# Decoder layer: order of the last joins' steps, and when routing's first rows are scaled and summed

**Profiler page.** How to read it: one execution, slowest core, us unless ns; L and a number is a source line. 1 busy time by engine, 2 the same in 40 slices (tenths; PEclk the granted TensorE clock), 3 DMA queues, 4 the chain that set the end, 5 groups by cost and what they waited for, 6 DMA issues and landing times.

```text
span 1161.4 us, 30371 instructions
## 1 busy us (share of the span) xinstructions
PE 1093.6 (94%) x12606; PEld 518.9 (45%) x12606; DVE 855.7 (74%) x1997; ACT 721.7 (62%) x835; POOL 145.7 (13%) x253
## 2 busy tenths in 40 slices
PE   4787999999999999999999999999999999878997
PEld 2443433332432333544454455555554553457554
DVE  4888566387778888889788889788887892268621
ACT  0345567887687877677776887677885779520111
POOL 3025125112111011000001000010000000000222
PEclk9898999999999999999999999999999999999999
DMA  5113407832011000103231301111102100088596
GB/s 170 32 36 97 118 17 132 182 46 75 16 39 46 16 16 4 52 27 89 77 105 59 95 16 30 53 48 31 30 5 68 30 17 3 19 282 226 192 349 166
DMA packets 79241, 90.24 MB, mean 78 GB/s; under 512 B 16016, under 2 KB 71632, under 8 KB 79104
## 3 DMA queue, kind: packets, MB, share of 16 engines
q1 hardware_dynamic: 73200, 79.91, 23.9%
q10 hardware_dynamic: 4368, 6.29, 1.8%
q0 software_dynamic: 1536, 2.10, 1.0%
HBM read 73.36 MB, written 14.91 MB: 76 GB/s over the span
## 4 chain that ended last, share of the span: by engine, by line
PE 83%; DVE 9%; issue 3%; ACT 3%; POOL 1%; DMA 1%; ACTq 0%; DVEq 0%
PE po L1795 25%; PE g L1903 16%; PE scores L1771 15%; PE scores L1775 6%; PE g L1888 3%; PE g L1848 2%; PE g L2000 2%; PE g L2024 2%; ACT probs L1202 2%; PE g L1878 1%; PE g L1838 1%; DVE mx L1473 1%; PE g L1894 1%; PE g L1882 1%; PE scores L1804 1%
## 5 line engine op out<-in xcount | busy, mean ns | idle before, releaser
L1202 ACT ACTIVATE probs<-scores 128x1024 f32<-128x1024 f32 (+2 forms) x736 | 676.9, 968 | 234.9 <-PE scores L1771 131.3
L1473 DVE TENSOR_REDUCE mx<-g 128x1 f32<-128x400 f32 (+1 forms) x1024 | 526.1, 568 | 81.9 <-PE g L1903 72.1
L1903 PE MATMUL g<-cross_region,even_region 96*32 96x400 bf16 (+1 forms) x4096 | 307.3, 336 | 0.4
L1771 PE MATMUL scores<-even_region,cross_region 99*32 99x512 bf16 (+1 forms) x3264 | 254.3, 379 | 2.5 <-ACT probs L1202 2.5
L1795 PE MATMUL po<-probs,cross_region 128*32 128x512 f32 (+1 forms) x1664 | 225.0, 594 | 0.8 <-ACT probs L1202 0.8
L1903 PEld LDWEIGHTS g<-cross_region,even_region 96*32 96x32 bf16 x4096 | 121.4, 95 | 182.3 <-DVE mx L1473 79.3
L1795 PE MATMUL po<-probs,self_region 128*32 128x512 f32 (+3 forms) x1280 | 150.2, 543 | 5.6 <-POOL probs L1065 5.0
L1771 PEld LDWEIGHTS scores<-even_region,cross_region 99*32 99x32 bf16 (+1 forms) x3264 | 99.7, 96 | 97.1 <-issue 42.7
L1775 PE MATMUL scores<-self_region 36*128 36x512 bf16 (+3 forms) x640 | 103.5, 356 | 7.6 <-ACT probs L1202 7.3
L1065 POOL TENSOR_SCALAR_AFFINE_SELECT probs<-probs 128x256 f32<-128x256 f32 x128 | 60.8, 484 | 269.5 <-ACT probs L1202 268.6
L1032 POOL TENSOR_TENSOR rstd<-mv,half 128x1 f32<-128x1 f32 x48 | 26.6, 555 | 516.4 <-DVE mv L1281 516.2
(11 more groups left out here) (295 smaller groups left out, 870.2 us busy)
## 6 DMA issues: line engine op xcount, KB each, us to landing
cross_region<-in_w SPq DMA_DIRECT2D x16, 1024.0 KB, 12.8
even_region<-xq_d SPq DMA_DIRECT2D x192, 64.0 KB, 2.3
self_region<-in_w ACTq DMA_DIRECT2D x6, 1024.0 KB, 6.6
self_region<-in_w SPq DMA_DIRECT2D x6, 1024.0 KB, 13.0
cross_region<-xk_d SPq DMA_DIRECT2D x24, 200.1 KB, 8.3
xb<-in_x SPq DMA_DIRECT2D x32, 128.0 KB, 2.8
xb<-x_d SPq DMA_DIRECT2D x32, 128.0 KB, 2.2
probs<-in_w SPq DMA_DIRECT2D x4, 1024.0 KB, 13.3
```

The source lines that it names most:

```text
L1202: act.activation(probs[0:rows, s % 4, :, off:], ps[s % 2][0:rows, :, off:], ACT.Exp, scale=LSCALE if QUADS[n][0] == "self" else 1.0).then_ ...
L1473: dve.reduce_max(mx[:, k % 2, b, h, c:c + 1], g[:, 0:n_keys], AX_X).then_inc(g_free, 1)
L1771: mm = pe.matmul(ps[s % 2][c:c + n_keys, a, :], k_cross[0:NS * DH + 3, h, i * P + c:i * P + c + n_keys], rhs, start=True, stop=True)
L1903: mm = pe.matmul(g[q:q + 32, 0:n_keys], q_max[k % 2][0:NS * DH, h, b * P + q:b * P + q + 32], k_cross[0:NS * DH, 4 * (k % 4) + h, start:st ...
```

**Timings so far.**

| | us |
|---|---|
| median of three runs (lowest, highest) | 1168.75 (1164.27, 1169.23) |
| profiled execution: its own time, its span | 1163.39, 1161.4 |
| busy: TensorE, VectorE, ScalarE | 1093.6, 855.7, 721.7 |
| last exponential of attention ends (timeline) | 1000.98 |
| last gate's logits are copied (timeline) | 1023.26 to 1023.43 |
| routing's first steps: scale, row maximum, subtraction, exponential (timeline) | 0.35, 0.42, 0.43, 0.42 |
| stretch 960 to 966: TensorE, VectorE, ScalarE busy | 6.00, 4.76, 4.95 |
| stretch 966 to 976: TensorE, VectorE, ScalarE busy | 9.11, 0.27, 9.40 |
| stretch 1008 to 1023.5: TensorE, VectorE, ScalarE busy | 8.99, 7.21, 3.31 |

**Task.**

```python
x = x + _L0_attn_ref(_layernorm(x), ...)
x = x + _L0_xattn_ref(_layernorm(x), ctx, ctx, Wq, Wk, Wv, Wo, bo)   # ends in out @ Wo.T + bo
x = x + _L0_ffn_ref(_layernorm(x), gate_query, log_temp, w1, b1, w2, b2)

# inside the ffn
gate_logits = einsum('bnd,ed->ben', x, gate_query)
t = gate_logits / exp(log_temp)
for _ in range(6):                       # sinkhorn
    t = t - logsumexp(t, axis=-2)        # over the 16 experts
    t = t - logsumexp(t, axis=-1)        # over the 2048 tokens
affinity = exp(t)
gates, idx = top_k(affinity, 64)         # 64 tokens for each expert
# gather, w1, gelu, w2, scatter-add into x
```

**Change tried.** It has two parts. In the last tile's joins the list now has `out_proj` of one block ahead of `x_turn` of the block before it, and each `gate` one round later. And the scaling, row maximum and subtraction of routing's first twelve blocks (three tiles), their exponential and their sum are put at three places amid the last tile's cross-attention: VectorE's scaling at eight quads, ScalarE's exponential at four quads, ahead of the last quad of the third group of heads, and VectorE's sum at that quad. After the last gate only the last four blocks are left for these steps.

```diff
--- before.py
+++ after.py
@@ -117,10 +117,11 @@
                 one, two, three = (use[n - d] if 0 <= n - d < len(use) else None for d in range(3))
                 s += [("a_turn", kind, *two)] if two else []
                 s += [("o_turn", kind, *one)] if one else []
-                s += [("norm", kind, *three), ("x_turn", kind, *three)] if three else []
+                s += [("norm", kind, *three)] if three else []
                 s += [("out_proj", kind, *two)] if two else []
-                s += [("gate", three[0])] if three else []
-            return s
+                s += [("x_turn", kind, *three)] if three else []
+                s += [("gate", use[n - 3][0])] if n >= 3 else []
+            return s + [("gate", use[-1][0])]
         for n in range(len(use) + (4 if kind == "cross" else 1)):
             if 0 <= n - 1 < len(use):
                 s += [("a_turn", kind, *use[n - 1])]
@@ -771,6 +772,10 @@
             rows = min(P, S - i * P) if kind == "cross" else P
             return off, rows
 
+
+        n_rows = last_in["cross", NT - 1, 2]
+        rows_scale, rows_exp, rows_sum = (("scores", n, 0) for n in (n_rows - 8, n_rows - 4, n_rows))
+
         ctx_splits = sum(1 for s in splits if s[0] == "ctx_k")
         ctx_parts = [-(-ctx_splits // 2), ctx_splits // 2]
         ctx_users = [g_at(s) for s in PLAN if s[0] in ("ctx_k", "ctx_v")]
@@ -1199,6 +1204,9 @@
                     if s >= 4:
 
                         act.wait_ge(pv_done, (s - 4) // 2 + 1)
+                    if step == rows_exp:
+                        act.wait_ge(sink_ready, 1)
+                        act.activation(affin[:, 0:TB - BPT, :], sink[:, 0:TB - BPT, :], ACT.Exp).then_inc(sink_act, 1)
                     act.activation(probs[0:rows, s % 4, :, off:], ps[s % 2][0:rows, :, off:], ACT.Exp,
                                    scale=LSCALE if QUADS[n][0] == "self" else 1.0).then_inc(exp_done, 1)
                 elif step[0] == "o_evac":
@@ -1218,9 +1226,9 @@
                         act.wait_ge(pv_done, last_quad["self", NT - 1] + 1)
                     load_w1(act, step[1])
                     load_w2(act, step[1])
-            act.wait_ge(sink_ready, 1)
-            act.activation(affin[:, :, :], sink[:, :, :], ACT.Exp).then_inc(sink_act, 1)
             act.wait_ge(sink_ready, 2)
+            act.activation(affin[:, TB - BPT:, :], sink[:, TB - BPT:, :], ACT.Exp).then_inc(sink_act, 1)
+            act.wait_ge(sink_ready, 3)
             act.activation(tmp16[:, 3, :], tmp16[:, 2, :], ACT.Ln).then_inc(sink_act, 1)
             act.wait_ge(g_free, TF["col_back"])
             act.activation(affin[:, :, :], sink[:, :, :], ACT.Exp).then_inc(sink_act, 1)
@@ -1312,10 +1320,30 @@
             dve.memset(slotted.rearrange("p s n c -> p (s n) c")[:, :, NS * NC:64], 0.0).then_inc(v_ones, 1)
             dve.wait_ge(s_w["bv"], 16 * DK)
             dve.tensor_copy(attn_t[:, :, :], bv_col.unsqueeze(2).broadcast_to((P, DK, P))).then_inc(bias_col, 1)
+            row, col = tmp16[:, 0, :], tmp16[:, 1, :]
+
+            def scale_rows(first, last):
+
+                blocks = slice(first, last)
+                wait_freed(dve, *[("gate", b) for b in range(first, last)])
+                link(dve.tensor_scalar(sink[:, blocks, :], logits[:, blocks, :], temp[:, 0:1], None, ALU.mult))
+                link(dve.reduce_max(row[:, blocks], sink[:, blocks, :], AX_X))
+                dve.tensor_tensor(sink[:, blocks, :], sink[:, blocks, :],
+                                  row[:, blocks].unsqueeze(2).broadcast_to((P, last - first, E)),
+                                  ALU.subtract).then_inc(sink_ready, 1)
+
             for step in PLAN:
                 kind = step[0]
                 if step in G_USE and BY[step] == "ACT" and kind not in ("ctx_k", "x_query"):
                     continue
+                if step == rows_scale:
+                    dve.wait_ge(temp_ready, 1)
+                    link(dve.reciprocal(temp[:, 0:1], temp[:, 1:2]))
+                    scale_rows(0, TB - BPT)
+                elif step == rows_sum:
+                    dve.wait_ge(sink_ready, 1)
+                    dve.wait_ge(sink_act, 1)
+                    link(dve.reduce_sum(row[:, 0:TB - BPT], affin[:, 0:TB - BPT, :], AX_X))
                 if kind == "stats":
                     u = step[3]
                     dve.wait_ge(x_loaded[u % 4], 16 * (u // 4 + 1))
@@ -1506,22 +1534,15 @@
             def over_blocks(v):
                 return v.unsqueeze(1).broadcast_to((P, TB, E))
 
-            row, col = tmp16[:, 0, :], tmp16[:, 1, :]
             dve.wait_ge(const_ready, 6)
-            dve.wait_ge(temp_ready, 1)
-            link(dve.reciprocal(temp[:, 0:1], temp[:, 1:2]))
-            wait_freed(dve, *[("gate", b) for b in range(TB)])
-            link(dve.tensor_scalar(sink[:, :, :], logits[:, :, :], temp[:, 0:1], None, ALU.mult))
-
-            link(dve.reduce_max(row, sink[:, :, :], AX_X))
-            dve.tensor_tensor(sink[:, :, :], sink[:, :, :], over_experts(row), ALU.subtract).then_inc(sink_ready, 1)
-            dve.wait_ge(sink_act, 1)
-            link(dve.reduce_sum(row, affin[:, :, :], AX_X))
+            scale_rows(TB - BPT, TB)
+            dve.wait_ge(sink_act, 2)
+            link(dve.reduce_sum(row[:, TB - BPT:], affin[:, TB - BPT:, :], AX_X))
             dve.tensor_copy(tmp16[:, 2, :], row).then_inc(sink_ready, 1)
             link(dve.reduce_sum(col, ident[:, :].rearrange("p (c e) -> p e c", e=E), AX_X))
             dve.tensor_copy(same_expert.rearrange("p (c e) -> p c e", e=E),
                             col.unsqueeze(1).broadcast_to((P, NCH, E))).then_inc(same_ready, 1)
-            dve.wait_ge(sink_act, 2)
+            dve.wait_ge(sink_act, 3)
             link(dve.tensor_tensor(sink[:, :, :], sink[:, :, :], over_experts(tmp16[:, 3, :]), ALU.subtract))
 
             dve.reduce_max(col, col_view(sink[:, :, :]), AX_X).then_inc(router_pe, 1)
@@ -1531,7 +1552,7 @@
             dve.tensor_scalar(turned[:, 0, :], ones[0:E, :], turned[:, 1, 0:1], None, ALU.mult).then_inc(router_pe, 1)
             g = tail_full(dve, "col_back")
             dve.tensor_tensor(sink[:, :, :], sink[:, :, :], over_blocks(g[:, 0:E]), ALU.subtract).then_inc(g_free, 1)
-            dve.wait_ge(sink_act, 3)
+            dve.wait_ge(sink_act, 4)
 
 
             for it in range(SINK_ITERS):
```

**Predicted.** Between the last quad and the last gate, one chain over all engines was to bound the kernel, with no engine full. Gains 3.3 + 0.55 less costs 0.7 and 0.35 made 2.8: 1168.75 - 2.8, so 1165.9 us, range 1162.0 to 1169.0.

**Outcome.** The kernel needs nearly the same time, 0.31% less.

| | before | after |
|---|---|---|
| median, us (14 runs each) | 1164.98 (1162.96 to 1169.23) | 1161.58 (1159.81 to 1165.43) |
| ratio after to before | | 0.9969, 95% interval 0.9956 to 0.9982 |
| profiled execution: time, span, us | 1163.39, 1161.4 | 1160.79, 1159.1 |

The kernel became faster by 0.31%, about 3.6 us (2.1 to 5.1). The first three runs of before, from which the prediction started, had a median of 1168.75; with eleven more it fell to 1164.98. Of 28 further runs of the kernel before, 19 took 1163.71 to 1166.70 us and nine 1169.00 to 1172.02, those nine at a mean granted clock of 0.978 to 0.981 where the 19 had 0.982 to 0.987, so a median of few runs depends on how many of them were long.

The account below looks back on a forecast made before the run.

Parts of the forecast that it names:

- The level: Whole kernel: 1168.75 us taken as the time before, less 2.8 us gained, giving 1165.9 us.
- The joins: Last joins: with the projection ahead, the period becomes about 2.4 to 2.7 us, gaining about 3.3 us over three periods.
- Routing's first steps: After the last gate: four steps over four blocks instead of sixteen lose 0.8 us in all, counted as 0.55 gained.
- The scaling amid the row maxima: Last tile's attention: some 1.2 us of scaling on VectorE holds up TensorE's banks, costing perhaps 0.7 us.
- The exponential of twelve blocks: Last tile's attention: some 0.35 us on ScalarE, busy 9.40 of 10 us, costing nearly all of that.

**Why the prediction was wrong in its level and in the moved steps, and right about the joins.**

The cause of the gain is the order of the last joins. With that order alone the kernel took 0.9958 (0.9941 to 0.9974) of the time before; with only routing's first steps moved, 1.0020 (1.0003 to 1.0038). Before, each block's projection stood in TensorE's queue behind the transposes of the block ahead, which waited for that block's norm. Now it runs while VectorE and GpSimd make the norm, and the four residual sums come 8.55 us from first to last instead of 11.63.

Step by step:

- **The level failed.** The forecast was 1168.75 less 2.8, so 1165.9 us, in a range of 1162.0 to 1169.0; measured were 1161.58. The step that failed took the median of three runs, 1168.75, as the time before; two of the three were above 1168, and the execution whose rows gave the terms had taken 1163.39. Fourteen runs of the unchanged kernel have 1164.98, 3.8 us lower; from there the same 2.8 us would have given 1162.2. That the difference came near 2.8 is in part luck, as misses of both signs in the terms below made up for each other. The measured difference of about 3.6 us (2.1 to 5.1) holds the forecast 2.8.
- **The joins, forecast at 3.3 us, were about right.** The traces show 3.08 between first and fourth sum with the first joins at 1.2 GHz, and 3.81 with TensorE's gaps filled and the clock full (7.82 us). The forecast's own figures don't agree: periods of 2.4 to 2.7 us would have saved 3.5 to 4.4, and losses of 1.4 and twice 1.0 add up to 3.4. The periods were 3.01, 2.62 and 2.92; at the full clock 2.30, 2.59 and 2.93. The last is set by something that the forecast left out: TensorE's own order. Behind each projection stand a filler, the transposes of the normed block and a gate, all ahead of the next block's transposes. The chain of waits after the change shows it:

```profile
1013.11 1.10 PE g L1909 x4
1014.21 0.43 PE scores L1825 x2
1014.64 0.22 PE g L1859 x2
1014.86 0.35 PE g L1937 x4
1015.21 0.28 PE g L1903 x2
1015.49 0.02 issue
1015.51 0.38 ACT attn_t L1167
1015.90 0.14 issue
1016.03 1.11 PE g L1909 x4
```

  These pieces sum to 2.92 us from one projection to the next, and no norm is among them any more.
- **Routing's first steps, forecast as a gain of 0.55 us, lost 0.44.** The step that failed took the end of TensorE's filler as fixed. The steps on VectorE and ScalarE did get shorter by 0.69 us, but the twelve filler matmuls, whose results nothing reads, took 5.47 us instead of 4.34, because the granted clock was at 1.2 GHz from the last gate on, and the transposes of the column maxima stood behind them. The last gate's logits, too, came 0.38 us later behind the fourth residual sum. With fillers in TensorE's earlier gaps the clock stayed full, the twelve took 2.84 us, and the 0.69 us arrived.
- **The scaling amid the row maxima, forecast at 0.7 us, cost 0.49.** The delay was there by 960.24, ahead of the moved exponential. With the three moved steps put where the maxima are over, attention took 0.07 us more than before, and 0.06 of that stood ahead of the first moved step.
- **The exponential of twelve blocks, forecast at 0.35 us, cost next to nothing.** The step that failed put it into the stretch in which ScalarE was busy 9.40 of 10 us, and read that as a full engine. It ran at 964.91, ahead of that stretch, where ScalarE had been busy 4.95 of 6.00, and took up the 0.27 us for which ScalarE had stood idle between two exponentials. Eight quads later, where ScalarE does more, it took up the 0.18 us of idle time behind its four exponentials: the last 22 took 21.69 us with it and 21.68 without.
- **The clock was not in the sum at all.** In the whole change's two traces it was at 1.2 GHz for about 6.8 us in the first joins and again from the last gate, against some 3.4 us each before. From attention's end to the first residual sum it took 7.11 us instead of 6.55, and 5.49 where fillers kept the clock full. A third stretch, in the routing's late steps, gave 1.25 us back by being absent. It was absent with the joins' order alone too, where those steps took 48.81 us, but there, at 50.05, with the whole change and its moved steps eight quads later. So it is part of the measured gain, and no run shows that the new order removes it.

The Trainium skill, TensorE: Matmul & The Clock Gate, under What's actually happening, states that the throttled clock is the default and that activity releases it. The traces agree: an idle gap of 0.80 us in TensorE right ahead of the first joins was followed by 1.2 GHz, and with filler matmuls put into this gap and into two behind it the clock there was full.

Left open: why the low stretches are long in one kernel and short in another. In the six traces without added fillers the second one was 3.4 us in the two kernels without moved steps and 6.8 in the four traces with them; the first was long in four and short in two, with no such order. The fillers went into three gaps at once, so it isn't shown which of them matters. And they did not end the low clock altogether: in the two kernels with fillers the routing's late steps had 6.8 us at 1.2 GHz and took 51.11 and 51.73 us instead of 48.78. The routing part's own price, 2.3 us (0.3 to 4.4) when made alone, is in the trace 0.5 us in the attention and 2.1 in the pieces from there to the read of the column maxima, which hold the longer stretches at 1.2 GHz; what made these long isn't shown.

**What to carry to other kernels.**

In a chain over several engines, look in each queue for an instruction that is ready but stands behind one that waits; changing the order of the queue costs nothing, and here it alone made the kernel faster. A step moved out of a chain is worth nothing if filler or a low clock stands at its end, and it costs where it lands: choose a place where the engine that it delays has gaps. Take the level of the time from as many runs as the spread needs, and forecast the ratio.

**What the runs showed that was not expected.**

- Unchanged stages shift whole executions: attention's end stood between 1000.97 and 1005.64 us in eight traces, while from a fixed pair of exponentials to that end it took 46.10 to 46.61 in all. Only distances inside one trace could be compared.
- An engine that is busy some 9.4 of 10 us could take in 0.36 us more at no cost that the trace shows: the 0.18 us idle behind each four exponentials was a wait between two engines, and the added step took its place once; behind it the waits came back.
- In three traces twelve equal filler matmuls took 2.84, 4.34 and 5.47 us, by how much of them ran at 1.2 GHz. Filler that was meant to keep the clock up became the thing waited for.
